# First 768 nodes counted in ten slot blocks instead of 640 in eight, and GpSimd pauses every seventh quad from the 56th on

### Which function is being tuned?

```python
def gnn(feat, src, dst, rel, ...):           # feat = layernorm(x), 3125 nodes x 256
    S = feat[src]                            # 100000 edges
    msgs = where(rel == r, edge_nn(S, W_rel[r], b_rel[r]), ...)     # two layers, r = 0, 1
    agg = segment_sum(msgs, dst, num_segments=n_nodes)
    gates = agg @ W_ih.T + b_ih + b_hh
    i, f, g, o = split(gates, 4)
    hn = sigmoid(o) * tanh(sigmoid(i) * tanh(g))
    return relu(relu(hn @ W1.T + b1) @ W2.T + b2) @ W3.T + b3
x = x + gnn(layernorm(x), src, dst, edge_type_2, ...)
x = x + ffn(layernorm(x))                    # the top 1561 nodes by a weight go through 256 -> 1024 -> 256
```

### Which lines change?

HOT becomes 6 and NK 10: 768 nodes are counted, in ten slot blocks. With the kernel's own bounds on where a block's edges may lie, TH goes from 359 to 393 tiles, COLD from 348 to 382, the gathered tiles from 434 to 400, their quads from 109 to 100, the chunk matmuls from 594 to 549, and the windows from 105 to 139. The last 37 windows are of one tile each (the last 3 before); since there are four banks for the windows, `count` now waits twice in four tiles where more than two windows begin in four tiles. Two slot blocks more are summed at two more places, `fifth` now serves two blocks of nodes (9 products instead of 4), and its selection matrices lie in `oh_row` where they fit. Some scratch rows move in SBUF.

The pauses stand ahead of quads 4, 8, ..., 56 as before, and then ahead of quads 63, 70, 77, 84, 91 and 98: 20 instead of 27. A burst of gathers between two pauses is 16 up to quad 56, and 28 from there.

```diff
-    HOT = 5
+    HOT = 6
-    NK = 8
+    NK = 10
-    BURST = 4
+    FIRST_BURSTS, LATER_BURST = 14, 7
+    PAUSES = [4 * i for i in range(1, FIRST_BURSTS + 1)]
+    PAUSES += range(PAUSES[-1] + LATER_BURST, NQ, LATER_BURST)
...
-                    landed.append(begin + 1.25 * quad_tiles(k) + (3.0 if k % BURST == 0 and k else 0.0))
+                    landed.append(begin + 1.25 * quad_tiles(k) + (3.0 if k in PAUSES else 0.0))
...
-                if s and s % BURST == 0:
+                if s in PAUSES:
                     pool.wait_ge(gathered[(s - 1) % RQ], landed_at(s - 1))
                     for i in range(12):
                         last = nc.gpsimd.memset(pause_out[:, i, :], 0.0)
                     last.then_inc(paused, 1)
-                    pool.wait_ge(paused, s // BURST)
+                    pool.wait_ge(paused, PAUSES.index(s) + 1)
...
                 elif kind == "fifth":
-                    mine = [k for k in range(NK) if (1, k) in CHOSEN]
                     b = big("fifth", s)
-                    for k in mine:
-                        last = nc.tensor.matmul(b[:, 0:D], chosen[1, k], slot_sums(k), start=(k == mine[0]), stop=(k == mine[-1]))
+                    for o in range(HOT - RING0):
+                        mine = [k for k in range(NK) if (1 + o, k) in CHOSEN]
+                        for k in mine:
+                            last = nc.tensor.matmul(b[:, o * D:(o + 1) * D], chosen[1 + o, k], slot_sums(k), start=(k == mine[0]),
+                                                    stop=(k == mine[-1]), skip_group_check=True)
...
                 elif t % 4 == 1:
-                    ahead = [n for n in range(j, NWIN) if t < WINS[n][0] <= t + 4]
+                    ahead = starting(t, 4)
+                    if len(ahead) > 2:
+                        ahead = starting(t, 2)
                     if ahead:
                         pe.wait_ge(big_free, at[("big", "window", ahead[-1])] - 3)
                 elif t + 1 < TH:
                     q = (t + 1) // 4
+                    if len(starting(t - 2, 4)) > 2 and starting(t, 2):
+                        pe.wait_ge(big_free, at[("big", "window", starting(t, 2)[-1])] - 3)
                     pe.wait_ge(rows_by_dve if by_dve(q) else rows_by_act, q // 2 + 1)
```

More of the change, by code:

```diff
@@ L174, in build @@
             CHOSEN[0, k] = (lo, min(hi, RING0 * P))
-        if hi > RING0 * P:
-            CHOSEN[1, k] = (max(lo, RING0 * P), hi)
-    assert HOT == RING0 + 1 and RING0 * P <= 512
+        for o in range(HOT - RING0):
+            if lo < (RING0 + o + 1) * P and hi > (RING0 + o) * P:
+                CHOSEN[1 + o, k] = ((RING0 + o) * P, (RING0 + o + 1) * P)
+    assert RING0 < HOT <= RING0 + 2 and RING0 * P <= 512
     CHUNKS = sorted((q, b) for b in range(HOT, NB) for q in range((first_tile(b) - COLD) // 4, (end_tile(b) - 1 - COLD) // 4 + 1))
@@ L242, in build @@
         span_t = half_a[:, 2 * TW:2 * TW + TH]
-        slot_row = half_a[:, 2 * TW + 384:2 * TW + 384 + NK * P]
-        win_low = half_a[:, 2 * TW + 384 + NK * P:2 * TW + 384 + NK * P + TH]
-        assert TH <= 384 and 2 * TW + 384 + NK * P + TH <= KC * 3 * D + KC * H
+        slot_row = half_a[:, 2 * TW + TH:2 * TW + TH + NK * P]
+        win_low = half_b[:, 2048 + TW:2048 + TW + TH]
+        assert 2 * TW + TH + NK * P <= KC * 3 * D + KC * H and 2048 + TW + TH <= HC * D + KC * 512 + 4 * D
         ring = sb("ring", [P, RQ * 4 * W], F16)
@@ L278, in agg @@
             return agg_ring[:, (b - RING0) % AB, :]
-        more_sums = sb("more_sums", [P, 3, D])
+        more_sums = sb("more_sums", [P, NK - 4 - (HOT - RING0), D])
         def slot_sums(k):
@@ L284, in slot_sums @@
                 return fT[:, :, :].rearrange("p c n -> p (c n)")[:, k * D:(k + 1) * D]
-            return more_sums[:, k - 4, :] if k < 7 else agg_ring[:, 0, :]
-        chosen, used = {}, 0
+            return agg_ring[:, NK - 1 - k, :] if k >= NK - (HOT - RING0) else more_sums[:, k - 4, :]
+        chosen, used = {}, [0, 0]
         for (o, k), (lo, hi) in CHOSEN.items():
-            chosen[o, k] = oh_key[:, used:used + 2 * (hi - lo)].bitcast(F32)
-            used += 2 * (hi - lo)
-        assert used <= KR * 512
+            n = 1 if o and used[1] < RR * 4 * P else 0
+            home = (oh_key, oh_row)[n]
+            chosen[o, k] = home[:, used[n]:used[n] + 2 * (hi - lo)].bitcast(F32)
+            used[n] += 2 * (hi - lo)
+        assert used[0] <= KR * 512 and used[1] <= RR * 4 * P
         def feat(t):
@@ L977, in _ @@
                 elif kind == "fifth":
-                    nc.scalar.activation(agg(HOT - 1), big("fifth", s)[:, 0:D], ACT.Copy).then_inc(big_free, 1)
+                    nc.scalar.activation(agg_ring[:, 0:HOT - RING0, :].rearrange("p t d -> p (t d)"), big("fifth", s)[:, 0:(HOT - RING0) * D], ACT.Copy).then_inc(big_free, 1)
                 elif kind == "gates":
@@ L1212, in general, with starting @@
                             pe.reg_add(rows_at[4 * b // NB], rows_at[4 * b // NB], 16)
+            def starting(t, m):
+                return [n for n in range(NWIN) if t < WINS[n][0] <= t + m]
             def count(t):
@@ L1585, in choose @@
                 for (o, k), (lo, hi) in CHOSEN.items():
-                    last = nc.vector.tensor_scalar(chosen[o, k], iota16[:, lo - 4 * P * o:hi - 4 * P * o], slot_node[:, k:k + 1],
-                                                   float(-4 * P * o), ALU.subtract, ALU.is_equal)
+                    last = nc.vector.tensor_scalar(chosen[o, k], iota16[:, lo if not o else 0:hi if not o else P],
+                                                   slot_node[:, k:k + 1], float(-P * (RING0 + o - 1) if o else 0), ALU.subtract,
+                                                   ALU.is_equal)
                 last.then_inc(chosen_ready, 1)
```

### What did one profiled run look like?

One profiled execution on the slowest core, in us unless ns is written; L12 is line 12 of the kernel. 1 busy time (PEld: TensorE's weight loads), 2 busy tenths in 40 slices (PEclk: granted clock), 3 DMA queues, 4 the chain that ended last, 5 costly groups with the idle time before them and its releaser, 6 DMA issues.

```text
span 833.5 us, 8769 instructions
## 1 busy us (share of the span) xinstructions
PE 714.2 (86%) x2829; PEld 412.1 (49%) x2829; DVE 406.9 (49%) x1303; ACT 307.7 (37%) x596; POOL 465.3 (56%) x850
## 2 busy tenths in 40 slices
PE   3989987798888899887968999999996399969986
PEld 1666762243544454443523565655652147437655
DVE  6659679978476546541134150342432115204375
ACT  1433449857364544520313324332230032222511
POOL 5000007777677667677776776666777677666000
PEclk9989998999999999998989999999997589979999
DMA  9211122132333333354333333233333333333004
GB/s 263 73 50 52 51 88 74 54 91 81 94 94 88 91 89 95 89 190 147 92 89 92 88 92 91 86 91 96 88 95 91 93 92 89 91 95 89 1 1 154
DMA packets 40994, 76.07 MB, mean 91 GB/s; under 512 B 8991, under 2 KB 26416, under 8 KB 40944
## 3 DMA queue, kind: packets, MB, share of 16 engines
q0 software_dynamic: 20832, 56.91, 23.7%
q1 hardware_dynamic: 19296, 17.77, 6.5%
q10 hardware_dynamic: 816, 0.79, 0.4%
HBM read 65.69 MB, written 9.75 MB: 91 GB/s over the span
## 4 chain that ended last, share of the span: by engine, by line
PE 39%; POOL 37%; issue 14%; DMA 6%; DVE 3%; ACT 1%; SPq 0%; DVEq 0%; POOLq 0%
POOL ring L866 36%; PE BIG L1096 13%; PE SM L1167 7%; PE BIG L1055 5%; DMA ring<-message_table,rowT 5%; PE AG L1260 4%; PE SM L1066 3%; PE AG L1066 2%; PE BIG L1036 2%; POOL pause_out L858 1%; PE SM L1142 1%; PE BIG L1083 1%; DMA X<-in_x 1%; DVE oh_key L1491 0%; DVE ve L1328 0%
## 5 line engine op out<-in xcount | busy, mean ns | idle before, releaser
L866 POOL DMA_INDIRECT ring<-message_table,rowT x434 | 441.9, 1018 | 252.6 <-issue 125.5
L1260 PE MATMUL AG<-ring,onehot 128*128 128x512 f16 x594 | 155.9, 405 | 64.0 <-DMA ring<-message_table,rowT 64.0
L1563 DVE TENSOR_SCALAR oh_key<-iota,lists 128x500 f16<-128x500 f16 (+4 forms) x359 | 107.9, 350 | 65.9 <-PE BIG L1230 64.7
L1260 PEld LDWEIGHTS AG<-ring,onehot 128*128 128x128 f16 x594 | 66.1, 117 | 142.2 <-DMA ring<-message_table,rowT 79.6
L1230 PE MATMUL BIG<-oh_key,oh_row 128*128 128x500 f16 (+4 forms) x359 | 100.4, 374 | 22.5 <-DVE oh_key L1563 11.1
L1605 DVE TENSOR_TENSOR onehot<-dst,iota_b 128x512 f16<-128x512 f16 (+3 forms) x163 | 63.0, 419 | 88.6 <-PE AG L1260 88.0
L1167 PE MATMUL SM<-half_b,late 128*128 128x256 f32 x400 | 93.7, 382 | 0.6 <-ACT late L1006 0.6
L1167 PEld LDWEIGHTS SM<-half_b,late 128*128 128x128 f32 x400 | 74.4, 190 | 18.0 <-issue 5.7
L1096 PE MATMUL BIG<-fT,half_a 128*128 128x512 f32 (+1 forms) x192 | 80.9, 576 | 0.8 <-issue 0.8
L1096 PE MATMUL BIG<-half_b,half_a 128*128 128x512 f32 (+2 forms) x200 | 73.0, 521 | 0.5 <-ACT half_b L976 0.5
L1230 PEld LDWEIGHTS BIG<-oh_key,oh_row 128*128 128x128 f16 x359 | 30.1, 99 | 75.2 <-DVE oh_key L1563 37.7
(11 more groups left out here) (178 smaller groups left out, 735.9 us busy)
## 6 DMA issues: line engine op xcount, KB each, us to landing
ring<-message_table,rowT POOLq DMA_INDIRECT x434, 2.8
message_table<-late SPq DMA_DIRECT2D x10, 512.0 KB, 3.7
out<-X SPq DMA_DIRECT2D x24, 128.0 KB
X<-in_x SPq DMA_DIRECT2D x4, 512.0 KB, 6.0
half_a<-in_f SPq DMA_DIRECT2D x1, 1024.0 KB, 7.8
half_b<-in_f SPq DMA_DIRECT2D x1, 1024.0 KB, 5.7
message_table<-late SPq DMA_DIRECT2D x2, 384.0 KB, 2.9
half_a<-in_w_ih_t SPq DMA_DIRECT2D x1, 768.0 KB, 4.3
```

Source lines behind the costliest of these rows:

```text
L866: nc.gpsimd.indirect_dma_start(ring[:, to * W:(to + 1) * W], None, table, bass.IndirectOffsetOnAxis(ap=rowT[:, t:t + 1], axis=0)).then_inc ...
L1260: mm = nc.tensor.matmul(AG[b % 2][:, :], hot[:, :, i], ring[:, to:to + W], start=(c == FIRST_OF[b] and i == lo), stop=(c == LAST_OF[b] and ...
L1563: nc.vector.tensor_scalar(oh_key[:, t % KR * 512:t % KR * 512 + k * A], iota16[:, 0:k * A], keyT[:, t:t + 1], None, ALU.is_equal).then_inc ...
```

### How fast was the old version?

| | |
|---|---|
| Time, median of 3 runs | 837.37 us (831.51 to 839.04) |
| Profiled execution | 835.29 us, of which the span of its instructions is 833.5 us |
| Mean granted TensorE clock | 0.953 |
| Busy share of the span: PE, PEld, DVE, ACT, POOL | 86%, 49%, 49%, 37%, 56% |
| Chain of work that ended last, by engine | PE 39%, POOL 37%, waiting for nothing that is shown 14%, DMA 6% |

### What happened to the run time?

The edit saved 1.6% of the run time.

The changed kernel takes 821.38 us (median of 4 runs, 819.54 to 829.63), the kernel before 838.0 (4 runs, 831.51 to 839.04): a ratio of 0.984, 95% interval 0.9803 to 0.9877, so 16.6 us or 1.6% faster. The profiled execution took 820.87 us, of which 819.0 are span, 14.5 less than before.

What follows compares the result with a forecast made beforehand. GpSimd was taken to bound stages 3 and 4, TensorE 1, 2 and 5. GpSimd's 60.4 us saved, less 42.0 of waits, ends gathers 18 us earlier; the stages sum to 14.5 us gained: 837.4 - 14.5 = 822.9, predicted 823 (815 to 829).

Steps and rivals of the forecast that it cites:

- The sum: Whole kernel, stage by stage from the counted part's end: 819.0 us of span, 14.5 less than 833.5.
- the 11.1: Start of stage 0, `aggT 0` to `gates 0`: 10.4 us before, less 1.1 and 0.4, plus 2.2.
- GpSimd's four waits: GpSimd waiting for TensorE to free the ring at quads 56, 59, 67 and 75: together 42.0 us.
- The counted part: Work before stage 0: quad 45 lands at 409.2, 81 matmuls follow, `aggT 0` at 428, 34 us later.
- Edits that cost nothing here: Selection matrices, weight loads behind the last two dense blocks and ScalarE's 34 more evictions: covered, no cost.
- VectorE's 34 comparisons: Added VectorE comparisons beside GpSimd's gathers: taken as 0 us, bounds 0 and 51.
- The clock in stage 0: Stage 0, after TensorE idles for 5 us: work at the 1.2 GHz level adds 2 us.
- The slower rivals: One-tile evictions on TensorE's path, 842 to 858 us, chance 0.07; gathers slower in long bursts, 880 to 910, chance 0.05.
- the pauses bring nothing: Waits for TensorE replace GpSimd's dropped pauses: 9 to 10 us of gain stay, about 827; no separate chance.

Runs made afterwards that it cites:

- the sixth block alone: Changed kernel, its order unchanged, with GpSimd pausing at every fourth quad throughout (24 pauses instead of 20); 825.09 us, ratio 0.9882 to the kernel before.
- the two gaps: Two runs of the changed kernel with extra GpSimd writes, about 11 us, ahead of quad 56 (821.93 us, ratio 0.9837) or quad 84 (833.5 us, 0.9961).
- the pauses alone: Kernel before, five counted blocks and order unchanged, with only the change's new pause list; 828.56 us, ratio 0.9888.
- Doubled evictions: Changed kernel with ScalarE evicting each of the 37 one-tile windows a second time; 824.07 us, ratio 0.9886 to the kernel before.
- Bursts of 28: Changed kernel with pauses ahead of quads 7, 14, ..., 98, 14 in all; 812.22 us, ratio 0.9693 to the kernel before.
- more places: Changed kernel without pauses, order made for later landings, four more places for blocks' sums; 784.68 us, ratio 0.9405 to the kernel before.

### Why was the prediction right?

**The sum.** The forecast was 823 us, the span 819.0, and the profiled execution had that span. The stages, forecast and measured: `aggT 0` 428 and 429.1, `aggT 1` 482 and 482.9, `aggT 2` 539 and 539.8, `aggT 3` 593.3 and 594.0, `aggT 4` 660.5 and 658.9, `aggT 5` 727.3 and 726.6, `aggT 6` 759.8 both, stage 6 59.2 both. So exact an end is partly luck. In the runs of the sixth block alone and of the two gaps, whose kernels are the same up to there, `aggT 0` came at 424.1, 430.3 and 431.6, so a match within a microsecond is more than such a time can show. And stage 0's 53.8 us, where 54 were forecast, hold two misses that cancel. From `aggT 0` to `gates 0` 9.6 us passed and not 11.1, since the 10.4 us of before, from which the 11.1 was made, began at the lower clock (0.50 in the window below, in the columns of the earlier trace rows): there the first eight records took 3.82 us, and now 2.39.

```profile
392.00:396.00 4.00, 4.00 (x8) 1.94 (x9) 0.29 (x1) 0.00 (x0) 2.43 (x3) 0.50 0.41 111
```

The other miss is the clock behind `n2`, below.

**GpSimd's four waits** were forecast at 18.4, 2.1, 11.1 and 10.4, together 42.0; they are 15.7, 3.4, 11.7 and 11.3, and all waits for TensorE 42.7. The two gaps show that the mechanism is the one that was named: at quad 56 GpSimd's time is covered, at quad 84 it is not. The first wait is 2.7 us shorter than forecast because GpSimd came to quad 56 later, at 470.06 (469.61 + 0.45) and not at 466.4; 2.7 us of that are the long landing that follows here.

**The counted part.** The order's end (17 dense matmuls behind the last chunk, a copy, an add) was read rightly. The step "the last thing in it that needs a fresh gather is quad 45" was off: the last chunk, of quad 47, also waited, 0.54 us, since its quad landed late. GpSimd's timeline shows the last gathers of quads 45 and 47, and the pause behind quad 47:

```profile
406.50 0.94 POOL L871 DMA_INDIRECT ring<-message_table,rowT  x1 [0.30 <-issue]
...
416.96 0.95 POOL L871 DMA_INDIRECT ring<-message_table,rowT  x1 [0.30 <-issue]
422.46 0.45 POOL L863 MEMSET pause_out<- 128x4 f32 x12 [4.56 <-DMA ring<-message_table,rowT]
```

That landing took 4.56 us and not 1.89. SyncE had issued two weight loads into `half_a`, of 768 and 1024 KB, at 412.8 and 413.2, and the DMA engines were full when the quad's gathers had to land (in the columns of the earlier trace rows):

```profile
414.00:418.00 4.00, 3.85 (x19) 2.10 (x18) 2.66 (x10) 0.00 (x0) 3.12 (x3) 1.00 0.95 360
418.00:420.00 2.00, 2.00 (x11) 1.28 (x10) 0.00 (x0) 0.00 (x0) 0.00 (x0) 1.00 1.02 395
```

The prediction had these loads among the "Edits that cost nothing here". They cost TensorE 0.54 us, and GpSimd 2.7 that the wait at quad 56 covered. The wait for the same landing was 4.4 to 5.3 us in all five other runs with six blocks that pause ahead of quad 48, each time beside these loads; no run took the loads away.

**VectorE's 34 comparisons** were set at 0 between bounds of 0 and 51. From the first gather to the last of quad 45 it is 406.50 - 126.4 = 280.1 us, and before 406.33 - 128.5 = 277.8. The 2.3 us between the two are within the spread of executions: the same stretch took 280.5 us in the run of the pauses alone, with five blocks, and 275.2, 278.3 and 281.6 in the runs of the sixth block alone and of the two gaps, with six. So no cost of the comparisons is seen, and 0 was a fair choice; at the longest, 281.6, it would be 0.11 us for each. The first gather, 2.1 us earlier in this execution, was foreseen by no step either. The Trainium skill (SBUF — State Buffer, "Who interferes with whom") says that a VectorE instruction in a mode with two ports and GpSimd lock each other out of a shared pair of ports for the whole instruction. Whether these comparisons run in such a mode no run shows, and at this spacing no such cost is seen.

**The clock in stage 0.** I added 2 us for work at the lower level. The granted clock is still 0.50, the 1.2 GHz level, at 468 to 471, where TensorE is busy after 5.27 us of waiting, and `F1` took 16.34 us in place of 13.97, 2.4 more. `n2T` ahead of it took 1.97 in place of 1.04, so the lower level cost 3.3 us in all.

**The slower rivals.** Doubled evictions cost 2.7 us, where 21 us on the path would have cost 21. Bursts of 28, and of all 400, are as fast for a gather as those of 16. The pauses alone gave 8.5 us, so "the pauses bring nothing" falls for five blocks; for six the 4 us are within the intervals.

**What the forecast didn't ask.** It priced each pause at 2.31 us and took the fourteen early ones as given. All pauses together were worth more than the change: 25 us of its time with six blocks (821.4 to 796.0) and 47 of the kernel before. And the sixth block's gain stood on them, since without them it brought none. Why a pause was put there isn't shown by any run; other lists of edges were not tried.

### What carries over to other kernels?

Work taken off an engine is worth only what the engine behind it can use: follow each freed buffer to the instruction that frees it, and sum the new waits before the gain. A delay added at two places tells in two runs where an engine sets the time and where it is covered. Before work is shifted away from a busy engine, ask what makes it busy: here a fixed drain did, and with it gone the shift brought nothing, while an order made anew for the landings, with more places, gave the six blocks some 8 us. And an end that is right to the microsecond can hold misses that cancel: compare the terms, and know how far the same kernel's own times spread.

### What did the runs show of the hardware?

- 400 and 434 indirect gathers without a pause, the first 224 and 268 of them in a row without a wait over 1 us, keep a median of 946 ns each, and the slowest took 3.1 to 3.2 us with pauses and without.
- GpSimd's wait for a landing, mostly 1.8 to 1.9 us, was 4.4 to 5.3 us where two loads of 768 and 1024 KB ran beside it, with the DMA engines' share at 0.95 to 1.02 in the changed kernel.
- The granted clock of TensorE fell in the last part of its idle 5.27 us and stayed at 0.50 for some 9 us, most of them work. The windows of the changed kernel, in the columns of the earlier trace rows:

```profile
459.00:462.00 3.00, 0.00 (x0) 0.00 (x0) 2.68 (x10) 0.00 (x0) 2.09 (x4) 0.87 0.32 96
462.00:464.00 2.00, 0.00 (x0) 0.00 (x0) 1.66 (x7) 0.21 (x1) 1.70 (x2) 0.50 0.43 115
...
471.00:474.00 3.00, 3.00 (x8) 1.41 (x7) 0.00 (x0) 0.88 (x2) 0.00 (x0) 0.92 0.00 0
474.00:478.00 4.00, 4.00 (x11) 1.78 (x10) 0.00 (x0) 1.43 (x3) 0.00 (x0) 1.00 0.00 0
```

- The first gather, behind the same preparation, started anywhere from 126.4 us (changed kernel) to 129.6 (bursts of 28), and the later times of a profiled run move with it; single spans are not compared closer than that.
- Twelve small writes and a wait for them took 0.5 us when they followed each other (252 in 10.4 us), while a gather behind one such wait started 0.27 us late.
